# Norms in two halves with a GpSimd power, attention weights cast on ScalarE, the first expert rounded in three pieces

**Profiler page.** The page is one execution under the profiler, slowest core; times in us unless marked ns, Lnnn a source line. Parts: engine busy times, 40 slices in busy tenths (PEclk is TensorE's granted clock), DMA queues, the critical chain, the costliest instruction groups (busy, mean ns, idle before and its releaser), DMA issues.

```text
span 237.5 us, 3493 instructions; the slowest of 8 cores (234.3 to 237.5 us)
## 1 busy us (share of the span) xinstructions
PE 222.8 (94%) x1124; PEld 156.5 (66%) x1124; DVE 178.1 (75%) x464; ACT 129.6 (55%) x231; POOL 113.6 (48%) x126
## 2 busy tenths in 40 slices
PE   7499999999999869899999999999999999999994
PEld 2176888788788544766665544455678888888871
DVE  4457778988988967796699982383677898878664
ACT  2356574677476140464567868303657567766540
POOL 3105686889877420021013435200467587777650
PEclk9979999999999958999999999999999999999999
DMA  4995049963431300000000000000004980000001
GB/s 115 285 276 155 11 78 221 323 150 91 132 96 40 129 0 4 0 0 1 3 3 1 4 1 4 0 0 3 0 1 145 250 224 6 0 1 0 3 0 44
DMA packets 16386, 16.63 MB, mean 70 GB/s; under 512 B 1904, under 2 KB 10736, under 8 KB 16368
## 3 DMA queue, kind: packets, MB, share of 16 engines
q1 hardware_dynamic: 16096, 16.27, 25.2%
q10 hardware_dynamic: 272, 0.13, 0.2%
HBM read 16.07 MB, written 0.29 MB: 69 GB/s over the span
## 4 chain that ended last, share of the span: by engine, by line
PE 60%; DVE 20%; ACT 6%; issue 6%; DMA 3%; POOL 2%; SPq 1%; DVEq 0%; ACTq 0%
PE psum L994 13%; PE psum L995 13%; PE psum L996 12%; DVE shared L727 6%; PE psum L1161 5%; PE psum L1076 4%; PE psum L1202 4%; ACT shared L523 4%; PE psum L1131 3%; DMA w_raw<-in_L_ffn_w_down 3%; DVE w_lo L779 2%; PE psum L1179 2%; POOL qt L423 2%; DVE qt L735 2%; DVE xn L933 1%
## 5 line engine op out<-in xcount | busy, mean ns | idle before, releaser
L423 POOL TENSOR_TENSOR qt<-shared,qt 128x512 fp32r<-128x512 f32 x62 | 89.4, 1443 | 58.8 <-DVE qt L735 33.0
L727 DVE TENSOR_TENSOR shared<-psum,shared 128x512 f32<-128x512 f32 x62 | 42.6, 688 | 22.8 <-ACT shared L523 22.1
L530 ACT CAST qt<-shared 128x512 fp32r<-128x512 f32 x46 | 28.6, 621 | 42.2 <-DVE shared L727 42.2
L994 PE MATMUL psum<-xt_hi,w_hi 128*128 128x512 f32 x128 | 51.1, 399 | 0.0
L995 PE MATMUL psum<-xt_lo,w_hi 128*128 128x512 f32 x128 | 51.0, 398 | 0.0
L996 PE MATMUL psum<-xt_hi,w_lo 128*128 128x512 f32 x128 | 50.6, 395 | 0.0
L523 ACT ACTIVATE shared<-psum 128x512 f32<-128x512 f32 x62 | 36.8, 596 | 6.1 <-PE psum L996 5.2
L779 DVE TENSOR_TENSOR w_lo<-w_raw,w_hi 128x512 fp32r<-128x512 f32 x39 | 32.4, 832 | 0.0
L994 PE MATMUL psum<-qt,w_hi 128*128 128x512 f32 (+1 forms) x66 | 27.0, 409 | 4.1 <-POOL qt L423 4.0
L1076 PE MATMUL psum<-idle 128*128 128x512 bf16 x102 | 27.6, 418 | 1.2 <-DVE idle L845 1.2
L994 PEld LDWEIGHTS psum<-xt_hi,w_hi 128*128 128x128 f32 x128 | 24.3, 190 | 6.1 <-DVE shared L727 0.3
(11 more groups left out here) (161 smaller groups left out, 278.9 us busy)
## 6 DMA issues: line engine op xcount, KB each, us to landing
shared<-cw_dram SPq DMA_DIRECT2D x16, 256.0 KB, 6.7
w_raw<-in_L_ffn_w_gate SPq DMA_DIRECT2D x14, 256.0 KB, 3.8
w_raw<-in_L_ffn_w_up SPq DMA_DIRECT2D x14, 256.0 KB, 4.3
w_raw<-in_L_ffn_w_down SPq DMA_DIRECT2D x14, 256.0 KB, 5.3
qt<-mt SPq DMA_DIRECT2D x16, 2.0 KB
out<-x_sb SPq DMA_DIRECT2D x4, 64.0 KB, 1.6
shared<-in_L_attn_Wqkv SPq DMA_DIRECT2D x1, 192.0 KB, 4.3
bias<-in_L_attn_bqkv SPq DMA_DIRECT2D x1, 192.0 KB, 4.5
```

The costliest lines, as they stand in the source:

```text
L423: nc.gpsimd.tensor_tensor(h_lo[:, f, :], h_buf[:, f % 2, :], h_hi[:, f, :].bitcast(F32), ALU.subtract).then_inc(lo_done, 1)
L530: nc.scalar.copy(h_hi[:, f, :], h_buf[:, f % 2, :]).then_inc(hi_done, 1)
L727: nc.vector.tensor_tensor(h_buf[:, f % 2, :], U[buffer(n, f)], s_buf[:, f % 2, :], ALU.mult).then_inc(h_done, 1)
L994: nc.tensor.matmul(o, a_hi, b_hi, start=start, stop=False)
```

**Old kernel.**

| | before |
|---|---|
| time, median of 3 runs | 238.98 us (238.95 to 240.51) |
| the profiled execution's own time | 239.38 us |
| its span on the slowest core | 237.5 us (cores 234.3 to 237.5) |
| mean granted TensorE clock, by core | 0.975 to 0.997 of full speed |
| busy: TensorE, VectorE, ScalarE, GpSimd | 222.8, 178.1, 129.6, 113.6 us |
| chain that ended last: TensorE, VectorE, ScalarE | 60%, 20%, 6% of the span |
| matmuls on the tile of zeros | 102, 27.6 us |

**Task.**

```python
x = x + 0.5 * ffn(layernorm(x))
x = x + attention(layernorm(x))
x = x + 0.5 * ffn(layernorm(x))          # the same ffn weights again

def layernorm(x, eps=1e-5):
    return (x - mean(x)) / sqrt(var(x) + eps)

def ffn(x):                              # 8 experts, hidden 128, inner 512, no expert is skipped
    cw = softmax(x @ w_router) * softmax(x @ w_gating / 0.1)
    cw = cw / (sum(cw) + 1e-9)
    return sum(cw[e] * ((silu(x @ w_gate[e]) * (x @ w_up[e])) @ w_down[e]) for e in range(8))

def attention(x):                        # 16 heads of 8, causal
    q, k, v = x @ Wqkv + bqkv
    logits = q @ k.T * 8 ** -0.5 + plucker_bias(x @ W1p, x @ W2p) * plucker_scale
    return softmax(causal(logits)) @ v @ Wout + bout
```

**Patch.**

- A norm goes by halves of two tiles: statistics, moments and variance plus eps of each half on VectorE, then one GpSimd `pow` with -0.5 on a tile of 2 columns, then VectorE's normalisation. The eight VectorE operations of the reciprocal root are no longer used for norms.
- The attention's weights and biases are cast on ScalarE after the silu of the first two chunks of the eighth expert; their scalings and the negative identity move to GpSimd, among its constants; VectorE keeps the subtractions.
- The first expert's weights have a semaphore for each of their three loads, and ScalarE casts each piece by itself, the third after the first split of the tokens; the router's weights are loaded by ScalarE's queue.
- The last chunk of a layer has its high part cast by ScalarE instead of VectorE. In the last expert the sum of the expert before moves one chunk earlier.
- Fewer matmuls on zeros: 3 for 5 behind each expert layer, 11 for 16 ahead of the second norm's transposition, 15 for 22 ahead of the third's.

```diff
@@ sync
-                sp.dma_start(w_raw[:, s, 0:F], w_gate[e]).then_inc(w_ld[s], 16)
-                sp.dma_start(w_raw[:, s, F:2 * F], w_up[e]).then_inc(w_ld[s], 16)
+                landed = first_ld if n == 0 else [w_ld[s]] * PARTS
+                sp.dma_start(w_raw[:, s, 0:F], w_gate[e]).then_inc(landed[0], 16)
+                sp.dma_start(w_raw[:, s, F:2 * F], w_up[e]).then_inc(landed[1], 16)
...
             load_expert(0)
-            sp.wait_ge(wr_zero, 1)
-            sp.dma_start(wr_raw[:, 0:NE], w_router).then_inc(wr_ld, 16)
-            sp.dma_start(wr_raw[:, NE:NR], w_gating).then_inc(wr_ld, 16)
             load_expert(1)
@@ gpsimd
+            def root(j, half):
+
+                tiles = slice(2 * half, 2 * half + 2)
+                pool.wait_ge(var_done, 2 * j + half + 1)
+                nc.gpsimd.tensor_tensor(norm.rstd[:, tiles], norm.var[:, tiles], minus_half[:, tiles],
+                                        ALU.pow).then_inc(rstd_done, 1)
+
             nc.gpsimd.memset(wr_raw[:], 0.0).then_inc(wr_zero, 1)
+            nc.gpsimd.memset(minus_half[:], -0.5).then_inc(power_set, 1)
+            pool.wait_ge(power_set, 1)
...
             assert links == CONST_IDENT
+            root(0, 0)
+            root(0, 1)
             pool.wait_ge(wr_ld, 32)
...
+                elif i == 3 * NT + 3:
+
+                    link(nc.gpsimd.tensor_scalar(wa_raw[:, 0:D], wa_raw[:, 0:D], QSCALE, None, ALU.mult))
+                    link(nc.gpsimd.tensor_scalar(bias[:, 0:D], bias[:, 0:D], QSCALE, None, ALU.mult))
+                elif i == 3 * NT + 4:
+
+                    link(nc.gpsimd.tensor_scalar(minus_ident[:], ident[:], -1.0, None, ALU.mult))
...
+            root(1, 0)
+            root(1, 1)
             pool.wait_ge(lines_raw, 2)
...
+            root(2, 0)
+            root(2, 1)
             for n in range(NE, TURNS):
@@ scalar
             load_tokens(act, 1)
+            act.wait_ge(wr_zero, 1)
+            act.dma_start(wr_raw[:, 0:NE], w_router).then_inc(wr_ld, 16)
+            act.dma_start(wr_raw[:, NE:NR], w_gating).then_inc(wr_ld, 16)
...
-            act.wait_ge(w_ld[0], 48)
-            nc.scalar.copy(w_hi[:, slot(0), :], w_raw[:, raw(0), :]).then_inc(w0_hi, 1)
+
+            def first_high(i):
+                cols = slice(F * i, F * (i + 1))
+                act.wait_ge(first_ld[i], 16)
+                nc.scalar.copy(w_hi[:, 0, cols], w_raw[:, 0, cols]).then_inc(w0_hi, 1)
...
+            def attention_high(f):
+
+                if f == 0:
+                    act.wait_ge(const, CONSTS)
+                    nc.scalar.copy(wa_hi[:], wa_raw).then_inc(attn_w_hi, 1)
+                elif f == 1:
+                    nc.scalar.copy(wo[:, 0, :], wo_raw).then_inc(attn_w_hi, 1)
+                    for row, hi in ((0, bias_rows), (32, bias_hi)):
+                        nc.scalar.copy(hi[row:row + 1, :], bias[row:row + 1, 0:2 * D]).then_inc(attn_w_hi, 1)
...
                         silu(n, f)
+                        if n == NE - 1:
+                            attention_high(f)
...
-                        if f and not last_chunk(n, f):
+                        if last_chunk(n, f):
+                            high_halves(n, f)
+                        elif f:
                             high_part(n, f)
...
+            first_high(0)
+            first_high(1)
             high_xt(0)
+            first_high(2)
             high_weights(1, 0)
             take_logits(0)
@@ vector
+            def moments(j, half, loaded, count):
+
+                dve.wait_ge(loaded, count)
+                for t in (2 * half, 2 * half + 1):
+                    last = stats(t)
+                last.then_inc(stats_in, 1)
+                dve.wait_ge(stats_in, 2 * j + half + 1)
+                for t in (2 * half, 2 * half + 1):
+                    last = nc.vector.bn_aggr(norm.mv[:, t, :], norm.stats[:, t, :])
+                last.then_inc(mv_in, 1)
+                dve.wait_ge(mv_in, 2 * j + half + 1)
+                tiles = slice(2 * half, 2 * half + 2)
+                nc.vector.tensor_scalar(norm.var[:, tiles], norm.mv[:, tiles, 1], EPS, None, ALU.add).then_inc(var_done, 1)
 
             def normalise(j):
 
-                for t in range(NT):
-                    last = nc.vector.bn_aggr(norm.mv[:, t, :], norm.stats[:, t, :])
-                link(last)
-                link(nc.vector.tensor_scalar(norm.var[:], norm.mv[:, :, 1], EPS, None, ALU.add))
-                rsqrt(norm.rstd[:], norm.var[:], norm.scratch[:])
...
+                for half in range(2):
+                    dve.wait_ge(rstd_done, 2 * j + half + 1)
...
             def projection_weights():
-                dve.wait_ge(attn_ld, 16 * 7)
-                link(nc.vector.tensor_scalar(wa_raw[:, 0:D], wa_raw[:, 0:D], QSCALE, None, ALU.mult))
-                link(nc.vector.tensor_copy(wa_hi[:], wa_raw))
+                dve.wait_ge(attn_w_hi, 1)
                 nc.vector.tensor_tensor(wa_lo[:], wa_raw, wa_hi[:].bitcast(F32), ALU.subtract).then_inc(attn_w_done, 1)
 
             def output_weights():
-                dve.wait_ge(const, CONST_IDENT)
-                nc.vector.tensor_scalar(minus_ident[:], ident[:], -1.0, None, ALU.mult)
-                nc.vector.tensor_scalar(bias[:, 0:D], bias[:, 0:D], QSCALE, None, ALU.mult)
-                link(nc.vector.tensor_copy(wo[:, 0, :], wo_raw))
+                dve.wait_ge(attn_w_hi, 2)
...
-                nc.vector.tensor_copy(bias_rows[0:1, :], qk[0:1])
-                link(nc.vector.tensor_copy(bias_hi[:], qk))
+                dve.wait_ge(attn_w_hi, 4)
...
-                        if n > first + 1 and f == 3:
+                        if n > first + 1 and f == (2 if n == final else 3):
                             add(n - 1)
@@ tensor
                 for f in range(FC - LAG, FC):
                     down(end - 1, f)
-                keep_clock(5)
+                keep_clock(3)
...
-            keep_clock(16)
+            keep_clock(11)
...
-            keep_clock(22, 5)
+            keep_clock(15, 5)
             turn(2)
```

More of the change, by code:

```diff
@@ L25 @@
 CORES = 8
-Norm = namedtuple("Norm", "stats mv var rstd scratch")
+Norm = namedtuple("Norm", "stats mv var rstd")
 def macaron_block(nc, x, wqkv, bqkv, w1p, w2p, scale, wout, bout, w_router, w_gating, w_gate, w_up, w_down, out):
@@ L72, in macaron_block @@
         norm = Norm(*(sb("norm_" + n, [P, NT, *rest]) for n, *rest in
-                      (("stats", 6), ("mv", 2), ("var",), ("rstd",), ("scratch",))))
+                      (("stats", 6), ("mv", 2), ("var",), ("rstd",))))
+        minus_half = sb("minus_half", [P, NT])
         xn = sb("xn", [P, BANK])
@@ L149, in macaron_block @@
         w_ld = [sem(f"w_ld{s}") for s in range(RAWS)]
+        first_ld = [sem(f"first_ld{i}") for i in range(PARTS)]
         wr_ld = sem("wr_ld")
@@ L159, in macaron_block @@
         wr_done = sem("wr_done")
+        attn_w_hi = sem("attn_w_hi")
         attn_w_done = sem("attn_w_done")
@@ L162, in macaron_block @@
         dve_link = sem("dve_link")
+        power_set = sem("power_set")
+        stats_in = sem("stats_in")
+        mv_in = sem("mv_in")
+        var_done = sem("var_done")
+        rstd_done = sem("rstd_done")
         xn_done = sem("xn_done")
@@ L268, in loads @@
         def loads(n):
-            return (fresh(n) - 1) // RAWS + 1
+            return (fresh(n) - 1) // RAWS + (raw(n) != raw(0))
         def buffer(n, f):
@@ L327, in load_expert @@
                 e, s = EXPERTS[n], raw(n)
-                sp.dma_start(w_raw[:, s, 0:F], w_gate[e]).then_inc(w_ld[s], 16)
-                sp.dma_start(w_raw[:, s, F:2 * F], w_up[e]).then_inc(w_ld[s], 16)
+                landed = first_ld if n == 0 else [w_ld[s]] * PARTS
+                sp.dma_start(w_raw[:, s, 0:F], w_gate[e]).then_inc(landed[0], 16)
+                sp.dma_start(w_raw[:, s, F:2 * F], w_up[e]).then_inc(landed[1], 16)
                 sp.dma_start(w_raw[:, s, 2 * F:].rearrange("p (c h) -> p c h", c=FC),
-                             w_down[e].rearrange("(c p) h -> p c h", p=P)).then_inc(w_ld[s], 16)
+                             w_down[e].rearrange("(c p) h -> p c h", p=P)).then_inc(landed[2], 16)
             def spread_weights(layer):
@@ L391, in _ @@
                 sp.wait_ge(m_row[i], 32 * NP // 2)
-        CONST_IDENT, CONSTS = 5, 5 + 3 * NT + 6
+        CONST_IDENT, CONSTS = 5, 5 + 3 * NT + 9
         @block.gpsimd
@@ L530, in high_part, with high_halves @@
                 nc.scalar.copy(h_hi[:, f, :], h_buf[:, f % 2, :]).then_inc(hi_done, 1)
+            def high_halves(n, f):
+                q = n * FC + f
+                act.wait_ge(down_done, q - (FC - 1))
+                for cols, done, count, hi in ((HALVES[0], half_h, n // NE + 1, half_hi), (HALVES[1], h_done, q + 1, hi_done)):
+                    act.wait_ge(done, count)
+                    nc.scalar.copy(h_hi[:, f, cols], h_buf[:, f % 2, cols]).then_inc(hi, 1)
+            def attention_high(f):
```

(32 more changed lines are left out.)

**Outcome.** Run time went down by 1.7%.

| | before | after |
|---|---|---|
| time, median | 238.96 us (4 runs) | 234.86 us (4 runs, 234.22 to 235.94) |
| ratio to before, 95% interval | | 0.9831 (0.9802 to 0.9860) |
| span of the slowest core in the profiled execution | 237.5 us (core 0) | 233.1 us (core 1) |
| busy: TensorE, VectorE, ScalarE, GpSimd | 222.8, 178.1, 129.6, 113.6 us | 217.2, 173.4, 132.2, 120.8 us |

A forecast was written before the change was run, and what follows sets the result against it. TensorE, busy 94% of the span, bounds the kernel, so gains come only at joints where it waits or runs at low clock. 3.0 + 2.0 + 0.3 = 5.3 us, from 238.98 to 233.7 us, range 231.3 to 237.0.

The forecast's parts named there:

- The joint behind the first layer: End of first expert layer: 2.0 us of VectorE backlog removed, 1.0 us for shorter slow stretch and three idle matmuls: 3.0 us.
- the 2.64 us that it named: Last expert, first layer: from 80.05 to 82.69 us VectorE only rounds attention weights, so the last chunks come late.
- The scalings on GpSimd: Attention weights' scalings move from VectorE to GpSimd at the first layer's end; no cost entered in the sum.
- The norms: GpSimd power replaces eight small VectorE operations, a 1.58 us chain; 1.0 us off at each of two joints: 2.0 us.
- the strongest way to a slower kernel: Three norms: each tiny GpSimd power takes 3 us, each norm some 3 us later, clock falls: 242 us; chance of slower 0.04.
- The start: First expert's cast: three pieces start earlier, but ScalarE still waits for the second expert until 13.02: only 0.3 us credited.
- The last chunk: End of an expert layer: the last chunk's casts on ScalarE are worth nothing.

**Why the prediction was right, and where its terms were off.**

The prediction was 233.7 us in a range of 231.3 to 237.0; the kernel took 234.86 us. The main cause of the gain is the one that it put first: the rounding of the attention's weights no longer holds VectorE up in the last expert of the first layer. With this part alone in the old kernel the time was 236.62 us against 239.30 us, 0.9888 of it, and with this part alone undone in the changed kernel it went back to 238.0 us. The new norms, with the idle matmuls cut to fit them, make their two stretches 2.2 us shorter. That the sum came within 1.2 us is in part luck, as several terms were off in both directions.

- **The joint behind the first layer (last gate-up product to first residual add), forecast 3.0 us less.** The reading was right: a late last chunk, an idle TensorE, then half clock. The size was low. On the slowest core the joint fell from 10.80 to 6.57 us, 4.2 us. At full clock alone, with this part of the change alone, it fell from 8.63 us (cores 2 and 3 before) to 6.13 us, 2.5 us, where the prediction had put 2.0 us. Another 2.2 us (10.80 less 8.63) are the clock: in the kernel before it was granted at 0.50 from 86 to 90 us on core 0 and at 1.00 on core 2; it fell in this stretch on six of the eight cores before, and on none in the profiled execution after. The prediction had put 1.0 us on this and on three idle matmuls instead of five; the idle matmuls brought nothing here, as the joint is 6.11 to 6.15 us with five of them (the attention's part alone in the old kernel) and with three (the changed kernel with the moved sum put back, on the five cores where the subtraction of the next point took 0.41 or 0.42 us). And 0.43 us went back to the moved sum.
- **What held VectorE up.** The prediction credited the operations that were moved away. In the 2.64 us that it named, these take some 1.0 us; 1.37 us was one operation that stayed, the subtraction for 256 bias elements. It took 1.36 to 1.38 us on all eight cores before, where it started 0.42 to 0.43 us behind a low part of GpSimd (a subtraction of 128 x 512 elements), and 0.41 or 0.42 us on all eight after, where the two start within 0.01 us. The prediction did not foresee that this would fall too; that part is luck. With the scalings moved to ScalarE the two still start within 0.01 us, but on seven cores VectorE's subtraction took 1.56 or 1.57 us, with joints of 6.67 to 8.25 us, and on the eighth 0.41 us, with 5.94 us. The Trainium skill, "SBUF — State Buffer", "Who interferes with whom", says that a VectorE instruction with two SBUF inputs contends with a GpSimd instruction that reads SBUF, and that the order of issue decides which of them is blocked; the traces agree, with 0.41 against 1.56 us.
- **The scalings on GpSimd, counted as free.** This step failed. Three operations of 0.58, 0.61 and 0.85 us between low parts make the down products wait and lengthen the first layer's body (logits to last gate-up product) from 65.3 to 66.3 us. With the three on ScalarE it was 65.25 us again.
- **The norms, forecast 2.0 us less.** They brought 1.31 us at the second and 0.90 us at the third, 2.2 us. A power took 0.69 to 0.79 us where the strongest way to a slower kernel had supposed 3 us. That rival's 242 us does not add up as it is told: three norms 3 us later each add 9 us, and with the other gains kept (3.0 and 0.3 us) that is 244.7 us. With the old norms and the old idle matmuls in the changed kernel the time was 237.67 us, 2.8 us more, of which 2.2 us are these two stretches. With the old norms and the new, fewer idle matmuls it was 241.65 us; the new norms with the old number were not run, so the 2.2 us belong to both together.
- **The start, forecast 0.3 us less.** The limit named was the right one: the logits wait for the second expert's load. On the slowest core nothing was gained, 14.78 against 14.84 us. On the median something was: the logits are transposed at 13.7 us over the 48 cores of the six profiled kernels with the new start, at 14.3 us over the 16 cores of the two with the old one. The latest core of each kernel comes at 14.5 to 15.4 us with the new start, at 14.8 and 15.7 us with the old, so what the gain is worth in the kernel's time stays open.
- **The last chunk, forecast as worth nothing.** The casts on ScalarE are: with the sum of the experts back in its old place the end of the second layer took 5.14 us, 5.15 us before the change. The moved sum, which the prediction did not price, costs 0.43 us there, because GpSimd's low part beside it takes 1.73 us instead of 1.30 us.

In sum, of a forecast 5.3 us 4.1 us came, 4.4 us by the spans. The joint and the norms gave 1.4 us more than forecast on the slowest core. The scalings (0.88 us), the moved sum at the end of the second layer (0.43 us), a late load of token weights in the second layer, for which VectorE waits 2.02 us (0.50 us, on that core alone), the attention (0.17 us) and the start, which gave nothing on that core, took back more.

**What to carry to other kernels.**

Work taken off a late engine is worth the wait that it ends, plus the clock that TensorE keeps when the wait is short; the second term was nearly as large as the first here, 2.2 against 2.5 us. The engine that receives the work has a price too: look for what already waits for it, and for operations of VectorE and GpSimd with operands in SBUF that start together, since which of them comes first was worth a microsecond here and changed between kernels whose edits touched neither of the two. Idle matmuls that keep the clock up belong to the wait that they fill: when its length changes, in either direction, count them again.

**What the runs showed of the hardware that was not expected.**

- A VectorE subtraction of one partition and 256 elements takes 0.41 us or 1.56 us, by whether it or GpSimd's subtraction of 128 x 512 elements, started within 0.01 us, is served first.
- GpSimd's power of two columns on 128 partitions takes 0.69 to 0.79 us, about as long as VectorE takes for the product of 512 columns (0.69 us).
- With the old norms and too few idle matmuls, 1.88 us without a matmul were followed by half clock on some cores and by full clock on others: a projection matmul behind the same 1.88 us took 0.41 us on core 2 and 0.28 us on core 5 of one execution.
